# Score banks and the row maxima of layer 0's attention: four banks instead of three, 512-key pieces in a ring of three, 54 rows of maxima taken in the FFN instead of 36

## The edit

The scores get four banks (three from tile 492 on). In attention each row of maxima becomes two pieces of 512 keys, placed evenly up to tile 463, one beside a score tile of the other half of the array, in a ring of three single banks; each block's two halves of maxima are folded on VectorE. In front 54 rows are taken, as 108 pieces at six points of each of 18 FFN steps (in and behind the gate, up and down matmuls), and three turns instead of one. The pieces in front use the full height of the array: the keys come from two tiles `k_wide`, zero in the half that belongs to the other heads, which takes two memsets and six more loads. The projections of the first output tiles are placed singly.

```diff
-PLACES = 2 * (STEPS - PRE_FROM)
-PRE_ROWS = PLACES
+POINTS = 6
+PRE_ROWS = POINTS * (STEPS - PRE_FROM) // NCH
-ITEM_AT = (0, 2)
-THIRD_ROW_AT = (116, 220, 324)
+PIECES_TO = 463
-OUT_TILES = {0: 476, 2: 480}
-S_RING, P_RING = 3, 8
+OUT_TILES = {0: 474, 1: 476, 2: 478, 3: 480}
+SHRINK_AT = 492
+P_RING = 8
+ITEM_RING = 3
...
+def score_bank(at):
+
+    return at % 4 if at < SHRINK_AT else at % 3
...
 def attention_items():
...
+    while halves[0] or halves[1] or turned < NB:
+        half = 1 if at % HG < 2 else 0
+        ahead = [bool(pieces) and pieces[0][1] < turned + 2 for pieces in halves]
+        due = done * (PIECES_TO - first) < total * (at - first + 1)
+        if ahead[1 - half] and (not ahead[half] or len(halves[1 - half]) > len(halves[half]) + NCH):
+            half = 1 - half
+        if ahead[half] and due:
+            piece = halves[half].pop(0)
+            left[piece[1]] -= 1
+            done += 1
+            gap = gap + 1 if turned < NB and left[turned] == 0 and piece[1] != turned else 0
+            seq.append((at, piece))
...
+        if turned < NB and left[turned] == 0 and gap >= 2 and at % HG == HG - 1:
+            seq.append((at, ("turn", turned, None, None)))
+            turned, gap = turned + 1, 0
+        at += 1
...
 # SyncE
-            sp.wait_ge(k_ones, 1)
+            sp.wait_ge(k_ones, 3)
...
+                sp.dma_start(k_wide[t][r:r + DH, :], k[0:DH, :]).then_inc(k_in, 16)
+                sp.dma_start(k_wide[t][r + DH:r + ROWS, :], k).then_inc(k_in, 16)
+                sp.dma_start(k_wide[t][r + ROWS:r + HALF, :], k[DH:KEPT * DH, :]).then_inc(k_in, 16)
...
 # GpSimd
+            for t in range(2):
+                pool.memset(k_wide[t], 0.0).then_inc(k_ones, 1)
...
 # ScalarE
-                    act.activation(prob[at % P_RING], bank(at % S_RING), ACT.Exp, scale=SCALE).then_inc(p_ready, 1)
+                    act.activation(prob[at % P_RING], bank(score_bank(at)), ACT.Exp, scale=SCALE).then_inc(p_ready, 1)
...
 # VectorE
-                return bank(6 + j % 2) if j < PRE else bank(3 + 2 * ((j - PRE) % 2), 2)
+                return bank(6 + j % 2) if j < PRE else bank(4 + (j - PRE) % ITEM_RING)
...
-                elif kind == "row":
-                    dve.tensor_reduce(maxes[b % 2][:, h * TPC + a:h * TPC + a + 1], src, AX_X, ALU.max).then_inc(item_done, 1)
...
             for s in range(STEPS):
                 w = width_f(s % FT)
-                if s >= PRE_FROM:
-                    place(2 * (s - PRE_FROM))
+                for i in range(3):
+                    point(s, i)
                 dve.wait_ge(silu_done, s + 1)
                 dve.wait_ge(up_ready, s + 1)
                 if s:
                     dve.wait_ge(h_done, s)
                 dve.tensor_tensor(hid[0][0:w, :], sil[0][0:w, :], bank(1)[0:w, :], ALU.mult).then_inc(prod_done, 1)
+                point(s, 3)
                 dve.wait_ge(prod_done, s + 1)
                 dve.tensor_copy(h_hi[s % 2][0:w, :], hid[0][0:w, :]).then_inc(h_hi_done, 1)
+                point(s, 4)
                 dve.wait_ge(h_hi_done, s + 1)
                 dve.tensor_tensor(h_lo[s % 2][0:w, :], hid[0][0:w, :], h_hi[s % 2][0:w, :].bitcast(F32), ALU.subtract).then_inc(h_done, 1)
-                if s >= PRE_FROM:
-                    place(2 * (s - PRE_FROM) + 1)
+                point(s, 5)
...
 # TensorE
-                    pe.wait_ge(item_done, j - 1)
+                    pe.wait_ge(item_done, j - ITEM_RING + 1)
...
-                if kind == "piece":
+                if kind == "piece" and j < PRE:
+                    c, n = divmod(b, NG)
+                    h, kc = h
+                    last = pe.matmul(dst, q_slot[n][:, c, h % 2, a * P:(a + 1) * P].bitcast(F32R),
+                                     k_wide[h // 2][:, kc * CH:(kc + 1) * CH].bitcast(F32R), start=True, stop=True)
+                elif kind == "piece":
...
                 half(s, 0).then_inc(gate_ready, 1)
-                if s >= PRE_FROM:
-                    place(2 * (s - PRE_FROM))
+                point(s, 1)
                 if s:
                     pe.wait_ge(prod_done, s)
                 half(s, 1).then_inc(up_ready, 1)
+                point(s, 3)
                 if s:
-                    down(s - 1)
-                if s >= PRE_FROM:
-                    place(2 * (s - PRE_FROM) + 1)
+                    down(s - 1, range(TPC // 2))
+                point(s, 4)
+                if s:
+                    down(s - 1, range(TPC // 2, TPC))
+                point(s, 5)
...
-                elif at == 2:
-                    pe.wait_ge(y_evac, TPC + 1)
+                elif at < 4:
+                    pe.wait_ge(y_evac, TPC + at - 1)
                 else:
-                    pe.wait_ge(p_ready, at - S_RING + 1)
+                    pe.wait_ge(p_ready, SCORE_FREE[at])
```

More of the change, by code:

```diff
@@ L86, in ahead_items @@
     rows = [row for b in range(NB) for row in rows_of(b)][:PRE_ROWS]
[L87 to L97, removed]
+    seq, ends, turned = [], [], 0
+    for i, (_, b, qt, h) in enumerate(rows):
+        for kc in range(NCH):
+            seq.append(("piece", b, qt, (h, kc)))
+            if kc and i == NX * (turned + 1):
+                seq.append(("turn", turned, None, None))
+                turned += 1
+            ends.append(len(seq))
@@ L98 @@
+    return seq, ends, turned
+AHEAD_ITEMS, POINT_ENDS, AHEAD_TURNS = ahead_items()
 PRE = len(AHEAD_ITEMS)
+def score_bank(at):
+    return at % 4 if at < SHRINK_AT else at % 3
+SCORE_FREE = [max((i + 1 for i in range(max(0, at - 4), at) if score_bank(i) == score_bank(at)), default=0) for at in range(NB * PER_BLOCK)]
 def attention_items():
     rows = [row for b in range(NB) for row in rows_of(b)][PRE_ROWS:]
-    halves = [[row for row in rows if row[3] // 2 == half] for half in range(2)]
-    left = {b: sum(row[1] == b for row in rows) for b in range(NB)}
@@ L106, in attention_items @@
-    seq, turned, gap = [], 1, 0
-    at = HG * SLOTS_FROM
-    while halves[0] or halves[1] or turned < NB:
[L109 to L128, removed]
+    halves = [[("piece", b, qt, (h, kc)) for _, b, qt, h in rows if h // 2 == half for kc in range(NCH)] for half in range(2)]
@@ new lines, in attention_items @@
+    left = {b: NCH * sum(row[1] == b for row in rows) for b in range(NB)}
+    total, first = NCH * len(rows), HG * SLOTS_FROM
+    seq, turned, gap, done = [], AHEAD_TURNS, 0, 0
+    at = first
+    while halves[0] or halves[1] or turned < NB:
+        half = 1 if at % HG < 2 else 0
[9 more added lines that the diff above has]
+            seq.append((at, piece))
+        elif turned < NB and left[turned] == 0:
+            gap += 1
+        if turned < NB and left[turned] == 0 and gap >= 2 and at % HG == HG - 1:
+            seq.append((at, ("turn", turned, None, None)))
+            turned, gap = turned + 1, 0
+        at += 1
@@ L140, with point_items @@
 ALL_ITEMS = ITEMS + TAIL
+def point_items(s, i):
+    point = POINTS * (s - PRE_FROM) + i
+    if s < PRE_FROM or point >= len(POINT_ENDS):
+        return range(0)
+    return range(POINT_ENDS[point - 1] if point else 0, POINT_ENDS[point])
+AHEAD_TURN_STEP = {PRE_FROM + next(i for i, end in enumerate(POINT_ENDS) if end > j) // POINTS: item[1]
+                   for j, item in enumerate(AHEAD_ITEMS) if item[0] == "turn"}
 PART_FROM, PART_STEP = 494, 5
@@ L146 @@
 FIRST_ROW = {b: min(j for j, item in enumerate(ITEMS) if item[0] in ("row", "piece") and item[1] == b) for b in range(NB)}
-FOLDS = -(-PRE_ROWS // NX)
-FOLD_BEFORE = {TURN_AT[b] - 1: b for b in range(FOLDS)}
 ROWS_BY = {b: max(j for j, item in enumerate(ITEMS) if item[0] in ("row", "piece") and item[1] == b) + 1 for b in range(NB)}
+FOLD_BEFORE = {max(ROWS_BY[b], TURN_AT[b] - 1): b for b in range(NB)}
 NORM_AT = {item[1:3]: j for j, item in enumerate(ALL_ITEMS) if item[0] == "norm"}
@@ L342, in build @@
         oT = RX.take(KC * N).rearrange("p (k q) -> p k q", k=KC)
+        RX.again()
+        k_wide = [RX.take(N) for _ in range(2)]
         x_hi = RY.take(KC * N, F32R).rearrange("p (k q) -> p k q", k=KC)
@@ L511, in build @@
             "inv1_set inv1_ready norm1_ready on1_ready y1_ready res_ready").split()]
-        K_DMAS = 5
+        K_DMAS, K0_DMAS = 5, 16
         SLOT_DMAS, M_DMAS, O_DMAS, O1_DMAS = 4, 4, HG + 1, 2 * HG + 1
@@ L649, in _ @@
                     load_slot0(*slots[s])
-                if s == (NX + 1) // 2 + PRE_FROM + 1:
-                    max_rows0(0)
+                if s - 1 in AHEAD_TURN_STEP:
+                    max_rows0(AHEAD_TURN_STEP[s - 1])
             sp.wait_ge(y_evac, TT)
@@ L1168, in item_bank @@
                 kind, c, a, _ = ALL_ITEMS[j]
-                if j == len(ITEMS):
-                    return bank(3)
                 if kind == "heads":
@@ L1189, in item @@
                     f = FOLD_BEFORE[j]
[L1190 to L1193, removed]
+                    dve.wait_ge(item_done, ROWS_BY[f])
```

(38 more changed lines are left out.)

## The computation

```python
xn = _layernorm(x)                                 # x: (2, 1024, 512)
Q = (xn @ Wq + bq).reshape(B, N, 32, 16)           # 32 query heads of 16
K = xn @ Wk + bk                                   # one shared key head
V = xn @ Wv + bv
attn = softmax(einsum('bnhd,bkd->bhnk', Q, K) * scale)
x = x + einsum('bhnk,bkd->bnhd', attn, V).reshape(B, N, D) @ Wo + bo + ffn(xn)
# ffn: silu(xn @ gate) * (xn @ up) @ down, inner width 1376
```

## Where the time went without the edit

| what | value |
|---|---|
| time of the kernel, median of 3 | 790.38 us (788.11 to 791.57) |
| the profiled execution's own time | 791.0 us |
| its span on the slowest core (core 1) | 789.2 us |
| TensorE busy | 741.1 us (94%) |
| VectorE busy | 522.6 us (66%) |
| ScalarE busy | 408.7 us (52%) |
| GpSimd busy | 142.9 us (18%) |
| DVE reductions of 1024 keys (220) | 259.7 us, mean 1219 ns |
| DVE reductions of 512 keys (72) | 46.3 us, mean 682 ns |
| exponentials (512) | 268.4 us, mean 603 ns |
| granted TensorE clock, mean of each core | 0.961 to 0.985 |

### One profiled run, no edit

One profiled execution on the slowest core, in us unless ns is written; L12 is line 12 of the kernel. 1 busy time (PEld: TensorE's weight loads), 2 busy tenths in 40 slices (PEclk: granted clock), 3 DMA queues, 4 the chain that ended last, 5 costly groups with the idle time before them and its releaser, 6 DMA issues.

```text
span 789.2 us, 11031 instructions; the slowest of 8 cores (771.0 to 789.2 us)
## 1 busy us (share of the span) xinstructions
PE 741.1 (94%) x4168; PEld 414.4 (53%) x4168; DVE 522.6 (66%) x718; ACT 408.7 (52%) x774; POOL 142.9 (18%) x118
## 2 busy tenths in 40 slices
PE   3998999989999999999999999999998979988897
PEld 2777777767777434434444444444444446465554
DVE  5432566676656888888888888888833067647632
ACT  2551322212221588878878887687763533125544
POOL 3251544343345202000000100110001021220000
PEclk9999999999999999999999999999997999659899
DMA  8469655554320520000000000000000043410000
GB/s 224 115 181 206 161 144 130 131 133 115 100 80 14 153 75 9 9 8 6 6 7 9 9 9 9 9 9 9 2 9 0 1 147 99 129 41 6 13 5 34
DMA packets 51961, 50.37 MB, mean 64 GB/s; under 512 B 9588, under 2 KB 36612, under 8 KB 51908
## 3 DMA queue, kind: packets, MB, share of 16 engines
q1 hardware_dynamic: 51636, 49.29, 24.1%
q10 hardware_dynamic: 272, 0.37, 0.2%
HBM read 39.27 MB, written 6.95 MB: 59 GB/s over the span
## 4 chain that ended last, share of the span: by engine, by line
PE 82%; DVE 7%; issue 3%; DMA 2%; ACT 2%; SPq 2%; POOL 0%; ACTq 0%; DVEq 0%
PE ps L1641 19%; PE ps L1721 16%; PE ps L1437 10%; PE ps L1438 9%; PE ps L1439 8%; PE ps L1558 5%; PE ps L1781 3%; PE ps L1817 2%; PE ps L1552 2%; PE ps L1798 2%; DVE buffer L1199 1%; PE ps L1669 1%; PE ps L1501 1%; DMA buffer<-in_wgu 1%; PE ps L1676 1%
## 5 line engine op out<-in xcount | busy, mean ns | idle before, releaser
L1020 ACT ACTIVATE buffer<-ps 128x512 f32<-128x512 f32 x512 | 268.4, 603 | 101.1 <-PE ps L1641 100.6
L1199 DVE TENSOR_REDUCE buffer<-ps 128x1 f32<-128x1024 f32 x220 | 259.7, 1219 | 38.6 <-PE ps L1558 38.6
L1641 PE MATMUL ps<-buffer 64*128 64x512 f32 x512 | 186.6, 453 | 2.1 <-ACT buffer L1020 2.0
L1641 PEld LDWEIGHTS ps<-buffer 64*128 64x128 f32 x512 | 82.5, 185 | 158.2 <-ACT buffer L1020 131.0
L787 POOL TENSOR_TENSOR buffer<-buffer 128x512 fp32r<-128x512 f32 (+5 forms) x57 | 103.9, 1838 | 275.4 <-ACT buffer L898 120.0
L1437 PE MATMUL ps<-buffer 128*128 128x512 f32 (+2 forms) x336 | 138.0, 411 | 6.3 <-POOL buffer L787 3.9
L1558 PE MATMUL ps<-buffer 64*128 64x512 f32 x440 | 142.2, 436 | 1.1 <-DVE buffer L1199 1.1
L1721 PE MATMUL ps<-buffer 128*17 128x512 f32 x1024 | 136.3, 604 | 1.1
L1438 PE MATMUL ps<-buffer 128*128 128x512 f32 (+2 forms) x336 | 133.0, 396 | 0.0
L1439 PE MATMUL ps<-buffer 128*128 128x512 f32 (+2 forms) x336 | 132.7, 395 | 0.0
L1437 PEld LDWEIGHTS ps<-buffer 128*128 128x128 f32 (+2 forms) x336 | 62.8, 187 | 32.1 <-issue 11.4
(11 more groups left out here) (147 smaller groups left out, 535.7 us busy)
## 6 DMA issues: line engine op xcount, KB each, us to landing
buffer<-in_wgu SPq DMA_DIRECT2D x40, 256.0 KB, 4.7
buffer<-qparts SPq DMA_DIRECT2D x72, 128.0 KB, 4.3
buffer<-in_wdn SPq DMA_DIRECT2D x20, 256.0 KB, 2.8
qparts<-buffer SPq DMA_DIRECT2D x16, 256.0 KB
buffer<-in_x SPq DMA_DIRECT2D x8, 256.0 KB, 5.4
buffer<-buffer SPq DMA_DIRECT2D x59, 32.0 KB, 2.6
buffer<-kparts SPq DMA_DIRECT2D x10, 128.0 KB, 3.2
buffer<-buffer SPq DMA_DIRECT2D x78, 4.0 KB
```

The source lines that it names most:

```text
L1020: act.activation(prob[at % P_RING], bank(at % S_RING), ACT.Exp, scale=SCALE).then_inc(p_ready, 1)
L1199: dve.tensor_reduce(maxes[b % 2][:, h * TPC + a:h * TPC + a + 1], src, AX_X, ALU.max).then_inc(item_done, 1)
L1641: pe.matmul(bank(at % S_RING), k_slot[r:r + HALF, kt * P:(kt + 1) * P].bitcast(F32R), q_slot[n][r:r + HALF, c, h % 2, :].bitcast(F32R), st ...
```

## Measured

New time over old: 1.0155, so slower.

The changed kernel took 803.52 us (median of 10 runs, 797.71 to 810.20) against 790.84 us for the kernel before on the same chip: a ratio of 1.0155, 95% interval 1.0111 to 1.0200. It is slower, where 773 us was forecast.

A forecast was written before the change was run, and what follows sets the result against it. The prediction took a loop of engines in layer 0's attention as the bound, VectorE nearest the limit, TensorE behind a bank wait next. Its sum: 790.4 - 21 (attention) + 3 (front) + 1 (loads and memsets) = 773 us, range 763 to 785.

The forecast's parts named there:

- the loop of attention: Layer 0's attention: a quad falls from 2.60 us to 2.42, saving about 21 us over 115 quads.
- turns and folds: VectorE's work in attention: an estimated 0.1 us a quad on top of 2.26 us of pieces, making 2.36.
- The front: Before attention: the added pieces and turns lose about 6 us at worst, 3 likely; 3 entered the sum.
- the 4 us that their pitches gave: Before attention: 108 full-height pieces at 0.24 us are 26 us, against 22 us for 36 places of two half-height pieces.
- two more turns and the waits for banks: Before attention: two added turns and an occasional bank wait between two reductions add perhaps 2 us.
- mostly hidden; 1 us: Before attention: the six further loads of keys and two memsets hide behind other work, costing 1 us.
- the fourth piece's wait: Attention: a quad of four pieces still waits for the first piece's bank, as the ring holds three; quad taken at 2.42 us.
- The rival: Attention: VectorE and TensorE keep waiting for each other, quad stays 2.60 us, front pays 6 or more: about 798 us; slower 0.06.
- The saving: Attention: 0.18 us a quad times 115 quads, about 21 us, all on the path.

## Looking back

### Why the prediction was wrong

The kernel was forecast at 773 us and took 803.5 us against 790.8 us before. The forecast rested on the loop of attention, a quad of 2.42 us where it had been 2.60 (a quad is four score tiles and one group of value matmuls). That loop did get as fast as forecast, and the gain was lost at the places where the loop is interrupted, which the forecast priced at almost nothing.

**The main cause: TensorE waits for VectorE at each turn and its fold.** The change splits each row of maxima into two halves, and so gives each of the 16 blocks a fold on VectorE (0.17 us in the median) ahead of its turn, the transpose on TensorE. The fold is placed one item ahead of the turn, so it stands behind the reductions of the pieces in the banks, and TensorE, in program order, holds scores and value matmuls until it is done. On core 1, quads with a turn take 4.08 us against 2.57 without, where they cost nothing extra before (2.70 and 2.72): 13 of them lose 18 us, more than the other 102 of the first 115 quads gain (15.4 us). With the folds and their wait left out (and with them the maximum over the second 512 keys), and nothing else changed, attention spanned 355.9 us instead of 370.0 and these 13 quads took 40.9 us instead of 53.1 (35.1 before; in the rest TensorE waits for the block's last reductions, and with the turns later too they took 36.1); the kernel took 785.2 us where the kernel before took 789.4, by two executions. With the fold earlier and the turn at least six tiles behind its block's last piece it took 794.19 us, ratio 1.0024. The prediction allowed "turns and folds" 0.1 us a quad as VectorE's busy time. The step that failed is this one: what they cost is not busy time but a wait until VectorE has worked off its queue, 1.4 us of the loop each time on average.

**One fold took 4.36 us.** It is part of those 18 us: its quad took 7.7 us. It ran into a GpSimd instruction of 4.50 us; TensorE stood 5.2 us and its granted clock was 0.66 of full speed (2.4 GHz) in the ten microseconds from 310 us, where the kernel before has 1.00: the engine was granted its lower level, 1.2 GHz, for part of them. With the GpSimd instruction cut into four the fold took 1.12 us on the same core, and the value matmuls of layer 0 spanned 366.1 us instead of 370.0. The prediction did not look at what runs on GpSimd beside an operation with two SBUF inputs. The Trainium skill, SBUF — State Buffer, section "SBUF: two separate sides", says that a VectorE operation with two SBUF inputs and a GpSimd operation that reads SBUF lock the same pair of ports for a whole instruction, and that the second to start blocks. The trace agrees: 4.36 us beside 4.50, 1.12 us once the instruction was short.

**The front: +3 us and 1 for the loads were forecast, +10.3 measured.** Value matmuls began at 270.7 us instead of 260.4 (medians of the cores). The pieces themselves cost less than the 4 us that their pitches gave in the forecast: from step 4 to the last step of the FFN the kernel without the folds took 163.2 to 165.6 us over the eight cores, and the kernel before 162.1 to 162.9 on the three cores whose clock did not fall there, so that 36 more pieces cost some 2 us. The three turns in the FFN were mis-sized, though, by the same wait: with the folds that stretch took 167.9 us, without them 164.5, and 2 us had been put down for two more turns and the waits for banks. And "mostly hidden; 1 us" for the six loads was wrong: SyncE issues one every 0.46 us ahead of the weights of the third FFN step, for which TensorE then waited 5.8 us instead of 2.8. With the loads issued in the second step that wait was 3.0 us and attention began 3.7 us earlier. With the folds left out and the turns and the loads later, attention began at 261.6 us.

**The steady loop was forecast rightly.** 2.42 us a quad was the forecast, alternating 2.12 and 2.73 us are measured. VectorE's pieces of 0.64 us and the ring of three cost only what was forecast, the fourth piece's wait of 0.54 us. The rival, that small pieces and the ring hold the quad at 2.60, is refuted for the loop as such: with the folds left out and the turns and loads later, the 65 of the first 84 quads that have no turn and end no block took 2.43 us each at full clock, where such quads took 2.63 before.

**The saving was taken over all quads alike.** 0.18 us times 115 is 21 us. With the folds left out and the turns and loads later, the first 84 quads gave 11.7 us, not 15: the last quad of each block stayed at 2.75 us, as before, and a quad with a turn took 2.82 us. The other 31, of which some also carry normalisations and output projections and last 3.4 to 4.9 us, gave 1.6 us on core 1 and 3.1 on the two cores with the full clock there, not 5.6. So the change without these side costs is worth 15 us in attention, and the kernel then stood at 0.988 of the kernel before (785.9 against 795.7 us on that chip, two executions each). That the second stretch gains less because of these other items is read from the quads' lengths; no run tried it by itself.

**What the sum should have been:** in the medians of the cores, 10.3 us more in front, 0.8 in attention and 1.9 behind it, in layer 1. The 1.9 follow the clock and not the change: with either kernel a core took 154.1 to 155.1 us behind attention when it was granted 0.845 to 0.856 of the clock there, and 141.2 to 142.3 when it was granted 0.940 or more. These parts come from one execution of each kernel, whose slowest cores (789.2 and 796.0 us) lie 6.8 us apart and not 12.7; between these two cores the front is 5.4 us longer and attention 0.8. So the size of the front's share in the 12.7 us is known only roughly.

### What to carry to other kernels

When an operation on one in-order engine waits for one on another, price it by the work that stands ahead of both: here a turn with a fold of 0.17 us cost 1.4 us of the loop on average, the fold being issued one item ahead of its reader, with the reductions of up to three banks before it. Put such an operation as soon as its inputs exist and its reader several items later. Where it has two inputs in SBUF, look for a long GpSimd instruction that runs beside it. A load issued ahead of the weights can cost its issue time in the weights' arrival, even if nobody waits for the load itself: six of them at 0.46 us made TensorE's wait 3.0 us longer. And when single stretches are compared between two runs, compare cores that were granted the same clock in them.

### What the hardware showed that I had not expected

- A VectorE operation on 16 columns in SBUF took 4.36 us beside a GpSimd instruction of 4.50 us, and 1.12 us once that was split, while none of the changed kernel's 512 reductions from PSUM, many of them beside GpSimd instructions in the FFN, took over 0.69 us.
- 108 full-height pieces between the FFN's matmuls (and three turns without folds) took only some 2 us more than 72 half-height ones in pairs that overlap: 163.2 to 165.6 us against 162.1 to 162.9, on cores at full clock.
- Here the lower clock came with the stall and not with the load: 0.66 in the ten microseconds in which the 5.2 us wait ends, 1.00 in the ten after it, with TensorE busy 9.78 of 10 us.
- A short spell at the lower clock is worth as much as what was measured here. The same 31 quads of the same kernel (folds left out, turns and loads later) took 87.1 us on two cores with the full clock, 87.9 to 88.6 on five granted 0.981 and 91.0 on one granted 0.944.
